# Gated cross-attention with a routed FFN on Trainium2: four instead of two leading pairs of hidden tiles go down in fp32, and the work around it is moved

## What was changed

- Pairs 0 to 3 and 16 (it was 0, 1 and 16) go down in fp32; twelve pairs (it was fourteen) are split, nine of them on VectorE (it was ten), three on GpSimd (it was four). The split down weights shrink from 28 to 24 tiles.
- TensorE runs the up products of pairs 0 to 9 ahead of the first down product (it was 0 to 12), and those of 10 to 16 before the down products of pairs 1 to 6. ScalarE's squares follow a table.
- In the prelude VectorE computes the attention's biases before the scores are normalized, and the low parts of up piece 0 and of the router weights move from VectorE to GpSimd. VectorE and ScalarE cast one up piece each (it was two each), and DMA casts the other six. TensorE takes both tiles of the first up pair ahead of the sums of squares, does the query weights' product ahead of the transposes of x, and has six warming matmuls spread over the prelude in place of one of the seven at the start.

```diff
-FULL_FIRST = 2
+FULL_FIRST = 4
 FULL_LAST = 1
-AHEAD = 13
-UP_AFTER = {1: 13, 2: 14, 3: 15, 4: 16}
+AHEAD = 10
+UPS_BEFORE = {1: (10,), 2: (11, 12), 3: (13,), 4: (14,), 5: (15,), 6: (16,)}
+SQUARES_BY = {2: 1, 5: 2, 8: 3, 9: 5, 10: 7, 12: 8, 13: 10, 14: 11, 15: 13, 16: NPAIR}
-SQ_EARLY = 5
-SQ_LEAD = 6
-WARM = [7, 0, 0, 0, 0, 0, 0]
-UP_HI_DVE = (0, 1)
-UP_HI_ACT = (2, 3)
-UP_LO_EARLY = 5
-UP_LO_REST = 6
+WARM = [6, 1, 1, 1, 2, 1]
+UP_HI_DVE = (0,)
+UP_HI_ACT = (1,)
+UP_LO_EARLY = 3
+UP_LO_REST = 5
-LO_DVE = (2, 3, 5, 6, 8, 9, 11, 12, 14, 15)
-DN_DVE = 4
+LO_DVE = (4, 5, 7, 8, 10, 11, 13, 14, 15)
+DN_DVE = 3
...
@@ gpsimd @@
+            up_low(pool, 0)
             for p in range(len(UP_PIECES)):
                 if p not in UP_HI_DVE and p not in UP_HI_ACT:
                     pool.dma_start(up_hi[:, UP_PIECES[p], :], up[:, UP_PIECES[p], :]).then_inc(s_hicast[p], 16)
-            for p in range(1, UP_LO_EARLY):
+            up_low(pool, 1)
+            pool.wait_ge(s_rwhi, 1)
+            pool.tensor_tensor(rw_lo[:], par("rwT"), rw_hi[:].bitcast(F32), ALU.subtract).then_inc(s_rwlo, 1)
+            for p in range(2, UP_LO_EARLY):
                 up_low(pool, p)
@@ scalar @@
             act.activation(m2[:], m2_ps, ACT.Copy, scale=tg[:, 0:1]).then_inc(s_m2, 1)
+            for p in UP_HI_ACT:
+                up_high(act, act.copy, p)
             act.copy(rw_hi[:], par("rwT")).then_inc(s_rwhi, 1)
...
-            for p in UP_HI_ACT:
-                up_high(act, act.copy, p)
...
-            relu(0)
             done = 0
-            for j in range(1, AHEAD):
+            for j in range(NPAIR):
                 relu(j)
-                if done < min(SQ_EARLY, (j + 1) // 2):
-                    square(done)
-                    done += 1
-            for k in range(NPAIR):
-                while done < min(NPAIR - len(UP_AFTER) + sum(v < k for v in UP_AFTER), k + SQ_LEAD + 1):
-                    square(done)
-                    done += 1
-                if k in UP_AFTER:
-                    relu(UP_AFTER[k])
+                for s in range(done, SQUARES_BY.get(j, done)):
+                    square(s)
+                done = SQUARES_BY.get(j, done)
@@ vector @@
+            dve.wait_ge(s_wqcp, 1)
+            dve.tensor_copy(wq_c[:], wqc_ps).then_inc(s_wqc, 1)
+
             dve.wait_ge(l_x, 16)
...
+            dve.tensor_scalar(neg_mean, sc_mv[:, :, 0], -1.0, None, ALU.mult).then_inc(s_negm, 1)
+            dve.wait_ge(s_biasp, 2)
+            dve.wait_ge(s_tg, 1)
+            dve.tensor_scalar(bias_c[:], bias_ps, tg[:, 0:1], None, ALU.mult).then_inc(s_bias, 1)
+            dve.tensor_scalar(bias_o[:], bias_o_ps, par("bout"), tg[:, 0:1], ALU.add, ALU.mult).then_inc(s_bias, 1)
             for p in UP_HI_DVE:
                 up_high(dve, dve.tensor_copy, p)
...
-                    dve.scalar_tensor_tensor(out=shift[:], in0=sc_mv[:, :, 0], scalar=-1.0, in1=rz[:],
-                                             op0=ALU.mult, op1=ALU.mult).then_inc(s_shift, 1)
+                    dve.wait_ge(s_negm, 1)
+                    dve.tensor_tensor(shift[:], neg_mean, rz[:], ALU.mult).then_inc(s_shift, 1)
...
-            dve.wait_ge(s_biasp, 2)
-            dve.wait_ge(s_tg, 1)
-            dve.tensor_scalar(bias_c[:], bias_ps, tg[:, 0:1], None, ALU.mult).then_inc(s_bias, 1)
-            dve.tensor_scalar(bias_o[:], bias_o_ps, par("bout"), tg[:, 0:1], ALU.add, ALU.mult).then_inc(s_bias, 1)
-            up_low(dve, 0)
-            dve.wait_ge(s_rwhi, 1)
-            dve.tensor_tensor(rw_lo[:], par("rwT"), rw_hi[:].bitcast(F32), ALU.subtract).then_inc(s_rwlo, 1)
@@ tensor @@
+            pe.wait_ge(s_cmat, 2)
+            pe.wait_ge(l_pa, 16)
+            pe.matmul(wqc_ps, cmat[:, 0:H], par("wq"), start=True, stop=True).then_inc(s_wqcp, 1)
+            ...
             pe.wait_ge(s_ident, 1)
             pe.wait_ge(l_x, 16)
             for t in range(NT):
                 ins = pe.transpose(xT_ps[:, tile(t)], x_s[:, t, :], ident[:])
...
             pe.matmul(m2_ps, par("wvT"), wout_both, start=True, stop=True).then_inc(s_m2p, 1)
+            pe.matmul(bias_ps, wout_c, par("bv"), start=True, stop=False)
+            pe.matmul(bias_ps, cmat[:, 0:H], par("bout"), start=False, stop=True).then_inc(s_biasp, 1)
+            pe.matmul(bias_o_ps, par("wout"), par("bv"), start=True, stop=True).then_inc(s_biasp, 1)
...
             pe.wait_ge(s_z, NT)
-            keep_warm(banks[:, 2, :], WARM[3])
-            pe.matmul(bias_ps, wout_c, par("bv"), start=True, stop=False)
-            pe.matmul(bias_ps, cmat[:, 0:H], par("bout"), start=False, stop=True).then_inc(s_biasp, 1)
-            pe.matmul(bias_o_ps, par("wout"), par("bv"), start=True, stop=True).then_inc(s_biasp, 1)
             keep_warm(banks[:, 2, :], WARM[4])
...
             pe.wait_ge(s_xhi, 2)
-            up_high_x(0)
+            for i in range(PAIR):
+                up_high_x(i)
             sums_of_squares()
-            up_high_x(1)
             pe.wait_ge(s_xlo, 2)
             logits()
...
             for j in range(NPAIR - FULL_LAST):
-                if j in UP_AFTER:
-                    up_product(UP_AFTER[j])
+                for u in UPS_BEFORE.get(j, ()):
+                    up_product(u)
                 if j in FULL:
                     full_product(j)
```

More of the change, by code:

```diff
@@ L267, in build @@
         m2_ps = o_ps[:, 0:2 * H]
-        bias_ps, bias_o_ps = banks[:, 3, 0:1], banks[:, 3, 1:2]
+        bias_ps, bias_o_ps = bkB[:, 0:1], bkB[:, 1:2]
         q_n = y_ps
-        sig_e, den = (banks[:, 0, c:c + NT] for c in (304, 308))
+        sig_e, den, neg_mean = (banks[:, 0, c:c + NT] for c in (304, 308, 312))
         p_ps = banks[:, 0:2, P:2 * P].rearrange("p i (t k) -> p i t k", k=SEQ)
@@ L303, in build @@
         s_kTp, s_kT = sem("s_kTp"), sem("s_kT")
-        s_sc, s_scst, s_scmv, s_var, s_sigma, s_sige, s_rz, s_shift, s_maskt, s_z, s_p, s_den, s_rden, s_pn, s_pTp, s_pT0, s_pT1 = (
-            sem(f"s_{n}") for n in ("sc", "scst", "scmv", "var", "sigma", "sige", "rz", "shift", "maskt", "z", "p", "den", "rden",
+        s_sc, s_scst, s_scmv, s_var, s_negm, s_sigma, s_sige, s_rz, s_shift, s_maskt, s_z, s_p, s_den, s_rden, s_pn, s_pTp, s_pT0, s_pT1 = (
+            sem(f"s_{n}") for n in ("sc", "scst", "scmv", "var", "negm", "sigma", "sige", "rz", "shift", "maskt", "z", "p", "den", "rden",
                                     "pn", "pTp", "pT0", "pT1"))
@@ L566, in _ @@
             dve.tensor_scalar(ve[:], mv[:, :, 1], LN_EPS, None, ALU.add).then_inc(s_ve, 1)
-            dve.wait_ge(s_wqcp, 1)
-            dve.tensor_copy(wq_c[:], wqc_ps).then_inc(s_wqc, 1)
             dve.wait_ge(s_yp, 1)
@@ L783, in _ @@
             keep_warm(x2c_ps, WARM[0])
+            pe.wait_ge(s_cmat, 2)
+            pe.wait_ge(l_pa, 16)
+            pe.matmul(wqc_ps, cmat[:, 0:H], par("wq"), start=True, stop=True).then_inc(s_wqcp, 1)
+            pe.wait_ge(s_pad, 2)
+            pe.matmul(kT_ps, bk_pad[:].rearrange("p t d -> p (t d)"), ones_row[:], start=True, stop=False)
             pe.wait_ge(s_ident, 1)
@@ L789, in _ @@
             ins.then_inc(s_xTp, 1)
[L791 to L795, removed]
             keep_warm(banks[:, 3, :], WARM[1])
@@ L807, in _ @@
             ins.then_inc(s_kTp, 1)
+            keep_warm(banks[:, 3, :], WARM[2])
             pe.wait_ge(s_q, 1)
             pe.transpose(qT_ps, q_pad[:].rearrange("p t d -> p (t d)"), ident[:]).then_inc(s_qTp, 1)
-            keep_warm(banks[:, 3, :], WARM[2])
+            keep_warm(banks[:, 3, :], WARM[3])
             pe.wait_ge(s_qT, 1)
@@ L828, in _ @@
             for i in range(2):
+                if i == 1:
+                    pe.wait_ge(s_bias, 2)
                 for b in range(2):
```

## The program it belongs to

```python
# x, ctx: (64, 64, 128); H = 128, 64 experts of width 64, 8 chosen, one shared expert of width 256
q, k, v = layernorm(x) @ Wq + bq, ctx @ Wk + bk, ctx @ Wv + bv          # head width 8
scores = layer_norm_scores(q @ k.T / sqrt(128))                         # (s - mean) / (std + eps)
attn = softmax(scores + tiny_mask_term)
x = x + tanh(g_xattn) * (tile(attn @ v, 16) @ Wout + bout)

h = layernorm(x)
scores = sigmoid(h @ router_w.T); sfc = scores + correction_bias
# keep the 4 best of 8 groups (by the sum of their top 2), then the 8 best experts
w = 2.5 * scores[chosen] / (scores[chosen].sum() + 1e-20)
routed = sum_e w[e] * (relu(h @ up_w[e]) ** 2 @ down_w[e])
shared = relu(h @ shared_up_w) ** 2 @ shared_down_w
x = x + tanh(g_ffn) * (routed + shared)
```

## Baseline

| what | value |
|---|---|
| time, median of 3 (lowest, highest) | 83.05 us (82.94, 84.38) |
| profiled execution's own time, and its span | 82.81 us, 80.7 us |
| spans of the eight cores | 78.5 to 80.7 us |
| busy in the span: TensorE, VectorE, ScalarE, GpSimd | 71.6, 59.9, 43.7, 41.0 us |
| 42 to 50 us: TensorE, VectorE, ScalarE busy | 8.00, 5.54, 7.26 of 8 us |
| 50 to 58 us: TensorE, VectorE, ScalarE busy | 8.00, 8.00, 6.42 of 8 us |
| 58 to 66 us: TensorE, VectorE, ScalarE busy | 7.23, 8.00, 4.25 of 8 us |
| 66 to 74 us: TensorE, VectorE, ScalarE busy | 6.60, 8.00, 0.00 of 8 us |
| granted TensorE clock, 22 to 26 us and 34 to 74 us | 0.50 and 1.00 |

### One profiled run, no edit

How to read it: one execution, slowest core, us unless ns; L and a number is a source line. 1 busy time by engine, 2 the same in 40 slices (tenths; PEclk the granted TensorE clock), 3 DMA queues, 4 the chain that set the end, 5 groups by cost and what they waited for, 6 DMA issues and landing times.

```text
span 80.7 us, 1043 instructions; the slowest of 8 cores (78.5 to 80.7 us)
## 1 busy us (share of the span) xinstructions
PE 71.6 (89%) x314; PEld 53.5 (66%) x314; DVE 59.9 (74%) x139; ACT 43.7 (54%) x60; POOL 41.0 (51%) x55
## 2 busy tenths in 40 slices
PE   6978899894999999999999999999998879879930
PEld 2265777692997888888887658888867548548420
DVE  2273568895207899986995299999999999998070
ACT  4246123886407297999898997786998000000000
POOL 6413099469871220394043548993396694870000
PEclk9998555999755699999999999999999999999999
DMA  0879899961799799700058707707774976950003
GB/s 9 242 178 216 272 315 328 344 147 34 198 393 242 227 372 424 287 0 0 0 191 319 272 10 260 260 0 256 268 260 154 361 264 229 345 205 0 0 0 130
DMA packets 5477, 16.17 MB, mean 200 GB/s; under 512 B 864, under 2 KB 1376, under 8 KB 5472
## 3 DMA queue, kind: packets, MB, share of 16 engines
q0 software_dynamic: 3024, 10.36, 37.1%
q1 hardware_dynamic: 2304, 5.49, 23.7%
q10 hardware_dynamic: 144, 0.26, 0.9%
HBM read 6.67 MB, written 0.26 MB: 86 GB/s over the span
## 4 chain that ended last, share of the span: by engine, by line
PE 53%; DVE 12%; POOL 11%; issue 10%; DMA 4%; POOLq 3%; ACT 2%; DVEq 0%; ACTq 0%
PE banks L884 11%; PE banks L878 10%; PE banks L879 10%; PE banks L897 6%; DMA x_s<-in_x_tok 4%; POOL g_hi L443 4%; POOL g_lo L458 4%; PE banks L913 3%; POOLq L142 3%; PE banks L906 3%; PE banks L907 3%; POOL sigma L421 2%; PE banks L930 1%; POOL rstd L417 1%; ACT ctxT_v L508 1%
## 5 line engine op out<-in xcount | busy, mean ns | idle before, releaser
L878 PE MATMUL banks<-x_hi,up_hi 128*128 128x512 f32 x34 | 15.2, 448 | 0.0
L884 PE MATMUL banks<-x_lo,up_hi 128*128 128x512 f32 x34 | 14.2, 423 | 0.0
L879 PE MATMUL banks<-x_hi,up_lo 128*128 128x512 f32 x34 | 14.0, 412 | 0.0
L356 POOL TENSOR_TENSOR up_lo<-up_raw,up_hi 128x512 fp32r<-128x512 f32 (+1 forms) x7 | 10.1, 1454 | 6.2 <-DVE vw L743 4.4
L528 ACT ACTIVATE own<-banks 128x1024 f32<-128x1024 f32 x10 | 10.0, 1029 | 3.6 <-PE banks L884 3.5
L655 DVE TENSOR_TENSOR own<-own,banks 128x1024 f32<-128x1024 f32 x8 | 9.7, 1216 | 2.5 <-ACT own L532 2.5
L906 PE MATMUL banks<-g_hi,dn_hi 128*128 128x512 f32 x28 | 11.0, 393 | 0.0
L907 PE MATMUL banks<-g_hi,dn_lo 128*128 128x512 f32 x28 | 11.0, 392 | 0.0
L913 PE MATMUL banks<-g_lo,dn_hi 128*128 128x512 f32 x26 | 9.0, 427 | 2.2 <-POOL g_lo L458 1.5
L532 ACT ACTIVATE own<-own 128x1024 f32<-128x1024 f32 x10 | 10.2, 1055 | 0.0
L443 POOL DMA_DIRECT2D g_hi<-own x7 | 3.9, 551 | 9.1 <-DVE own L655 9.1
(11 more groups left out here) (162 smaller groups left out, 132.8 us busy)
## 6 DMA issues: line engine op xcount, KB each, us to landing
g_hi<-own POOLq DMA_DIRECT2D x7, 512.0 KB, 3.1
g_hi<-up_raw POOLq DMA_DIRECT2D x4, 512.0 KB, 3.4
up_raw<-in_up SPq DMA_DIRECT2D x3, 512.0 KB, 8.4
g_hi<-dn_raw POOLq DMA_DIRECT2D x3, 512.0 KB, 3.3
dn_raw<-in_dn SPq DMA_DIRECT2D x2, 640.0 KB, 5.1
dn_hi<-dn_raw POOLq DMA_DIRECT2D x2, 640.0 KB, 7.6
up_hi<-in_up POOLq DMA_DIRECT2D x3, 256.0 KB, 4.9
up_raw<-in_up SPq DMA_DIRECT2D x1, 640.0 KB, 11.7
```

Of the source, the lines that this page charges most:

```text
L356: eng.tensor_tensor(up_lo[:, UP_PIECES[p], :], up_raw[:, UP_PIECES[p], :], up_hi[:, UP_PIECES[p], :].bitcast(F32), ALU.subtract).then_inc( ...
L878: pe.matmul(h, up_hi[:, i, :], x_hi[:], start=True, stop=False)
L879: pe.matmul(h, up_lo[:, i, :], x_hi[:], start=False, stop=False)
L884: ins = pe.matmul(h, up_hi[:, i, :], x_lo[:], start=False, stop=True)
```

## Forecast, written ahead of the run

The prediction took the serial prelude, then a tail from 50 us with VectorE never idle and TensorE waiting, as the bounds: 83.05 - 1.0 (prelude) - 1.3 (tail) = 80.75, so 80.8 us, range 79.2 to 82.7.

## Measured

The kernel now needs 1.6% more time.

The changed kernel took 84.35 us (median of 4, 84.16 to 85.6) beside 83.69 us of the kernel before (median of 4, 82.94 to 84.38): a ratio of 1.016, 95% interval [1.010, 1.021]. It is slower by 1.0 to 2.1%; 80.8 us was forecast. On a second chip the same two gave 1.008 [1.002, 1.014], with medians of 84.12 and 84.10 us. All medians are of all runs, and all ratios are of the undisturbed ones alone, of which the kernel before had only a part (its medians of 25 runs are 84.43 us beside the first set of experiments and 84.10 beside the second), so the two need not agree.

The account below looks back on a forecast made before the run.

Parts of the forecast that it names:

- 1.0 us gained in the prelude: Serial prelude: with both low-part subtractions on GpSimd, the sums of squares and the logits come about 1.0 us earlier.
- 1.3 us in the tail: From 50 us on: 2.0 us less TensorE waiting against 0.7 us more matmul time, so -1.3 us.
- The mechanism forecast for the end of the prelude: End of prelude: VectorE, freed of two subtractions, can start `x_lo` right after `x_hi`; logits about 1.0 us earlier.
- The step that counted half-clock time as nothing: Prelude: the added warming matmuls stand in waits and may spare some half-clock time, counted as nothing.
- 2.0 us less waiting ahead of the low products: Tail, TensorE: more lead for the split pipeline removes most of the 2.2 us of waits, say 2.0.
- 0.7 us for two more fp32 pairs: Tail, TensorE: a full pair costs 1.72 us, a split pair 1.38; two more full pairs add 0.7 us.
- its squares come no later: Tail: squares in the new order come no later for the pairs VectorE needs next; no size given.
- the warning: GpSimd falls behind before its reciprocal root; routing weights over 1 us late, VectorE stays the bound: 84.3 us; slower 0.07.

Follow-up runs that it names:

- the first set of experiments: Kernel before with new tail alone, 84.34 us; changed kernel with old tail, 87.77, with nine opening warming matmuls, 86.0, with x's transposes first again, 85.2.
- the second: Second chip: changed kernel, 84.12 us; with old warming matmuls, 83.97; with x's transposes first too, 82.81; kernel before with query weights first, 84.8.

## Looking back

### Why the prediction was wrong

The forecast was 80.8 us, 1.0 us gained in the prelude and 1.3 us in the tail; measured was a loss, ratio 1.016 [1.010, 1.021], 84.35 us against 83.69.

**The main cause of the loss** is the new order at the very start: TensorE takes the product of the query weights and the bias row of the keys, and so the wait for their load, ahead of the transposes of x. Put alone into the kernel before, this order made it slower by 1.9% (ratio 1.019, interval 1.010 to 1.029); by the medians of all runs it is 0.7 us, 84.8 against 84.1, and three of its four runs lie above every one of 25 runs of the kernel before. That it costs is shown; its size is read as 0.7 to 1.6 us. Taken out of the changed kernel, with the warming matmuls put back as before, it gave 82.81 us (ratio 0.996) against 83.97 us (ratio 1.009) for the kernel that has the warming matmuls put back and keeps the new order, a difference of 1.2 us. On the slowest core of the changed kernel the transposes start at 5.74 us instead of 4.28: the load `pa_s` lands at 4.5 us, and the two small products take another 1.2 us. Nearly all that follows up to the logits is one serial chain from these transposes.

**The step of the prediction that failed first** was one of leaving out. The diff has these lines, and the prediction said nothing of them; its 1.0 us for the prelude held only what happens at its end, where the low part of the residual can follow the high part sooner. An order of work that is free by its data (both results are needed by the next product) was not free in time, since the long branch, transposes, copy, statistics, begins with x.

**The mechanism forecast for the end of the prelude was right as a mechanism, and was outweighed.** The low part `x_lo` starts 0.57 us after `x_hi` instead of 1.26, and on a core (1) whose TensorE has the full clock early the way from the start of the transposes to the scaling of the logits took 22.04 - 4.38 = 17.7 us, against 19.9 us on the slowest core before, where the router's products ran at half clock. On the slowest core after it took 26.01 - 5.74 = 20.3 us, as there the steps in between ran at half clock: four transposes in 1.11 us instead of 0.66, the products of `vw` in 3.62 instead of 2.57.

**The step that counted half-clock time as nothing failed too.** The prediction counted what the warming matmuls in the prelude might spare as nothing, and took the clock of the rest as unchanged. In one execution of the changed kernel, the five cores with transposes of 1.11 us scaled their logits at 24.5 to 26.0 us and spanned 81.6 to 82.3 us; two of the three with 0.66 us did so at 22.0 and 22.2 us and spanned 78.3 and 78.5 us. Over the profiled executions of the kernels with the new order 32 of 48 cores ran these transposes in 1.08 us or more, of those with the old order 11 of 32. These are one execution a kernel, and they differ: with the old order and the new tail alone it was five of eight cores. So the half clock was more frequent with the new order, but that the order causes it is not shown, and idle time ahead of the product does not explain it: with nine warming matmuls at the start, which left none, three cores still were at half clock. What decides it stays open. Nor did the warming matmuls between the steps show in the time: with them taken out the ratio was 1.009, with them 1.008 on the same chip, where I expected 0.985 to 0.995. Without them the latest logits were scaled 1.2 us earlier (24.69 us against 25.89), and that was lost behind the logits.

**The tail's gain of 1.3 us did not come.** The forecast set 2.0 us less waiting ahead of the low products against 0.7 us for two more fp32 pairs. With the tail alone put into the kernel before, the ratio was 0.998 (0.995 to 1.000), where 0.984 would have been the forecast. In the changed kernel TensorE's waits ahead of the low products went from 2.2 to 1.8 us, not to 0.2. The prediction took the work off VectorE and held that its squares come no later. It held for pairs 5 to 7 alone: pair 7's gated product starts 24.8 us after the logits are scaled (26.2 before), but pair 11's after 35.8 us (34.3 before), and those of pairs 0 to 4 start 0.8 to 1.4 us later than before, as the routing weights come late. The last up products are now spread between fp32 pairs, and ScalarE's ReLUs and squares wait for them: VectorE, which had no idle time from 50 us on before, now waits 1.92, 0.73 and 2.22 us for squares between 49 and 60 us. One of ScalarE's ReLUs waits 2.8 us for GpSimd's low part of a down piece, in whose tile it writes. The last subtraction of VectorE starts 49.0 us after the logits are scaled, where it was 48.8. The work that was taken off VectorE turned into idle time of VectorE. What paid for the 0.7 us more of TensorE in the kernel with the new tail alone was not singled out.

**The routing weights came 1.0 us late, as the warning had it, by another path.** The strongest way to the other side was that GpSimd falls behind with its reciprocal root, so that the routing weights and the gated products start over 1 us late. The root itself was in time: on the slowest core it started 0.09 us after its input and was done at 25.85 us, and the logits were scaled at 26.01, right after the router's last product (25.62 to 25.90). But the subtractions that GpSimd does behind the root now run beside the start of the routing on VectorE, whose first maximum took 1.27 us instead of 0.29, and the first gated product starts 10.27 us after the logits are scaled instead of 9.24. In seven profiled kernels with GpSimd's new order this was so on 54 of 56 cores; on the two others GpSimd was done before the maximum began, and it took 0.29, as on all 24 cores of the three kernels with the old order. What it costs at the end can be read where TensorE had the full clock from 20 us on: from the logits to the end it took 55.0 to 55.2 us on three cores of the kernel before with the new order alone and 55.2 on one core of the kernel before with the new tail alone, but 56.3 us or more on all eight cores of the changed kernel, some 1.1 us. On the slowest core of the kernel before this does not show, as nine of its up products at half clock (0.43 us apart, not 0.23) cost TensorE 1.8 us there by my estimate, and it took 56.5 us. No kernel was run that moves GpSimd's subtractions alone.

**Another cost lies behind the logits.** The down weights are loaded only after the last cast of the up weights, which GpSimd now issues after a subtraction and behind two more casts: the loads are issued at 25.88 us instead of 19.58 on the slowest cores. With the old order and the old warming matmuls restored, one core scaled its logits at 22.02 us and yet spanned 80.7 us, since its first down load held GpSimd for 6.5 us and the first fp32 pair for 1.35; another core with logits at 22.01 us had 2.8 us of the former and none of the latter, and spanned 78.3. With 56.3 us behind its latest logits (23.02 us) that kernel would have spanned 79.3 instead of 80.7 us, as an estimate. The same wait, 6.2 us, stands on the slowest core of the changed kernel with its warming matmuls put back. It is read from the traces; no kernel was run that moves this load alone.

### What to carry to other kernels

Where a serial prelude is followed by full engines, the first microseconds of the diff deserve the first look: a reordering that is free by its data still puts a load's landing and two small products ahead of the longest branch. Read every moved line of the chain, and price each by what starts behind it. Work taken off a full engine is worth something only if that engine's inputs come as early as before; so when the same change spreads its producers, follow one item from the producer through to it. Work moved to an engine that has time can still slow another engine that runs beside it, so look at what runs at the same moment on the critical chain. Two sums that come out equal before and after can hide a gain and a loss; compare cores at the same clock. In a program on several cores, read the slowest and the fastest core side by side: here they differed by 4 us in one execution, all of it ahead of the logits.

### What the runs showed of the hardware

**A mean granted clock of 1.000 can hide a half clock.** The record of core 4 after shows full speed in every slice, and the weight loads of its opening burst start 0.43 us apart:

```profile
1.16 0.15 PEld L774 LDWEIGHTS banks<-const-bfloat16-1.0 128*32 128x32 bf16 x1 [0.28 <-issue]
1.59 0.15 PEld L774 LDWEIGHTS banks<-const-bfloat16-1.0 128*32 128x32 bf16 x1 [0.28 <-issue]
```

512 columns in 0.43 us are 1.2 GHz, the lower of the two levels, and in the stage of the up products they come 0.23 us apart on the same core. In this execution the cores with less than 1.000 were those that had the full clock early, and the fastest were among them. That is no rule: in the kernel before with the new order alone, the three cores with 1.000 were the fastest (79.6 to 79.7 us), since the others ran their up products at half clock for some time. The Trainium skill, "TensorE: Matmul & The Clock Gate", section "Wait — 56ns, not 53.3ns?", gives 426.7 ns from start to start for 512 columns at 1.2 GHz; the trace agrees, with 0.43 us. The same page of the Trainium skill, section "Seeing it yourself", warns that the clock's events in a profile have been seen to be unreliable; here the lengths of known matmuls told what the clock's row did not.

**The same instructions, in the same execution, take the two levels on different cores.** The four transposes took 0.66 us on three cores and 1.11 us on five, 4 to 7 us into the program. On four of the five the slow lengths went on up to the products of `vw` (3.56 to 3.62 us), which ended at 19.4 us on core 4 though TensorE had no idle time from 12 us on; on the fifth these took 2.54 us. On one of the three, core 7, it was the other way round, 0.66 us and then 3.62.

**The same loads take different times on the cores of one chip.** On two cores that scaled their logits together (22.02 and 22.01 us) the down loads were issued at 24.93 and 23.27 us, since the last up cast landed then, and the first of them was there for its cast 6.1 and 4.1 us later (31.04 and 27.33).

**A VectorE instruction can take four times as long while GpSimd works.** The maximum over 128x128 elements took 1.27 us on the 54 cores where a GpSimd subtraction of 2.7 us ran at the same time, and 0.29 us on the 26 where none did.
